# Delta-net layer with attention and experts: six barrier-separated stages of a pair rewritten as one program of four interleaved units

## The diff under test

The three stage functions are replaced by one, `delta_net`, under a single barrier. A unit is half the tokens and half the heads (6 heads, 24 systems of two samples); four units follow each other at a distance of 13 marks, 12 of them convolution blocks. On every engine the instruction order is made by `merged`, which draws from several streams by their marks; the scan of unit u lies at the marks of unit u+1. Keys, products, inverses and values have two buffers each. The convolution has one bank pair, the rest of a unit's products share a ring of two banks, and the scan has four banks, in which gate products, output transposes and the projection also take their turn. The substitution runs on GpSimd alone, on 128 partitions; VectorE turns the blocks back in place of TensorE. Inverse and query-key products are held as 64 columns, and solving takes a 64x64 matmul for each sample. The wait for the output stores goes from the next turn's start to the end of the experts.

```diff
+def merged(*streams):
+    waiting = [[next(s), s] for s in streams]
+    while waiting:
+        first = min(waiting, key=lambda w: w[0])
+        mark = next(first[1], None)
+        if mark is None:
+            waiting.remove(first)
+        else:
+            first[0] = mark
+P = 13
+HU = 6
+SU = HALF * HU
+def delta_net(nc, t):
+    kqT, kd, pp, tt, v = ([p.sb(f"{n}{b}", sh) for b in range(2)] for n, sh in (
+        ("kq_T", [128, HALF, 3, 2, 128]), ("k_end", [128, HALF, 3 * 128]), ("qk", [128, HALF, HU, CK]),
+        ("inverse_T", [128, SU, CK]), ("v", [128, HALF, HU, DV])))
...
+    cv = p.ps("conv_ps", [128, 2, 512])
+    tb = [p.ps(f"work_ps{b}", [128, 512]) for b in range(2)]
+    ks = [p.ps(f"ks{b}", [128, 512]) for b in range(2)]
+    us = [p.ps(f"us{b}", [128, 512]) for b in range(2)]
...
+        ring += [(B + 8.30, "sel", u, 0), (B + 11.30, "x1", u, 0), (B + 11.70, "y1", u, 0), (B + 11.75, "y1", u, 1),
+                 (B + 12.30, "x2", u, 0), (B + 12.35, "x2", u, 1), (B + 12.80, "y2", u, 0), (B + 12.85, "y2", u, 1)]
...
+    def when(g):
+        return P * (g // HALF + 1) + P / HALF * (g % HALF)
...
+            def convolutions():                                   # TensorE
+                for u in range(UNITS4):
+                    for b in range(12):
+                        yield P * u + b - (2.0 if u == 0 and b == 0 else 0.0)
+                        k, start = 12 * u + b, at(u)[0] * CK
+                        if k:
+                            pe.wait_ge(conv_done, 3 * k)
+                        w = weight_block(u, b)
+                        for s in range(2):
+                            m = pe.matmul(cv[:, s, 0:PAD + N], t.w[:, w * 128:(w + 1) * 128],
+                                          t.hT[:, s, start:start + PAD + N], start=True, stop=True)
+                        m.then_inc(conv_ps, 1)
...
+            def solve(g):                                         # TensorE
...
+                for r in range(2):
+                    for k in range(3):
+                        for s in range(2):
+                            m = pe.matmul(us[r][rows2[s], k * DV:(k + 1) * DV], tt[u % 2][rows2[s], c * HU + 2 * k + r, :],
+                                          v[u % 2][rows2[s], c, 2 * k + r, :], start=True, stop=True)
+                    m.then_inc(u_ps, 1)
...
+            def scan():                                           # TensorE
+                for g in range(CHUNKS):
+                    W = when(g)
+                    yield W
+                    if not fresh(g):
+                        state_products(g)
+                    yield W + 0.1
+                    gate_products(g)
+                    yield W + 0.9
+                    solve(g)
+                    readings(g)
+                    yield W + 1.3
+                    updates(g)
+                    yield W + 1.35
+                    outputs(g)
+                    if g:
+                        yield W + 1.9
+                        turned(g - 1)
+                        yield W + 2.3
+                        projected(g - 1)
...
+            merged(gates(), convolutions(), local(), scan())
...
+            def inverses():                                       # GpSimd
...
+                    for j in range(BASE - 1):
+                        yield P * u + 8.6 + 0.13 * j
...
+                        link(g_.tensor_tensor(o, bc(a16[:, j + 1:, :, j:j + 1], *ish), bc(t16[:, j:j + 1, :, 0:w], *ish), ALU.mult))
+                        link(g_.tensor_tensor(T, T, o, ALU.subtract))
+                    yield P * u + 10.9
+                    g_.wait_ge(flip_ok, 2 * (u + 1))
+                    for dst, turned in ((tt32, ttT), (tn32, tnT)):
+                        g_.tensor_tensor(dst[:, :, :].rearrange("p g (b i) -> p g b i", b=2),
+                                         bc(turned[:, :, 0:SU].rearrange("p i g -> p g i").unsqueeze(2), 128, SU, 2, BASE),
+                                         bc(t.parity[:, :].unsqueeze(1).unsqueeze(3), 128, SU, 2, BASE),
+                                         ALU.mult).then_inc(blocks_ok, 1)
...
         with nc.Fori(0, PAIRS) as i:
+            start_pair(nc, t, src, i)
+            delta_net(nc, t)
             with ExitStack() as a:
-                start_pair(nc, t, src, i)
-                for half in range(2):
-                    project_keys(nc, t, half)
-                    with ExitStack() as b:
-                        t.tt = sb(f"inverse_T_{half}", [128, SYS, 128], c=b)
-                        t.v = sb(f"v_{half}", [128, HALF, NH, DV], c=b)
-                        invert_systems(nc, t, half)
-                        scan_chunks(nc, t, half)
```

More of the change, by code:

```diff
@@ L344, in project_keys @@
[L344 to L349, removed]
+    xs = p.sb("x_first", [128, SU, 32])
+    ot = p.sb("o_tile", [128, 2, HU, DV])
+    osq = p.sb("o_sq", [128, HU, DV])
+    oT = p.sb("o_T", [128, HU, 128])
+    ov = p.sb("o_var", [128, HU])
+    gt = p.sb("gate", [128, HU, DV])
@@ new lines, in delta_net, with bank, emptied @@
+    ring.sort()
+    place = {job[1:]: n for n, job in enumerate(ring)}
+    def bank(kind, u, n):
+        return tb[place[kind, u, n] % 2]
+    def emptied(eng, kind, u, n):
+        k = place[kind, u, n]
+        if k < 2:
+            return
+        _, kind, u, n = ring[k - 2]
+        if kind == "seg":
+            eng.wait_ge(exp_done, 3 * u + n + 1)
+        elif kind == "tok":
+            eng.wait_ge(tok_done, 6 * u + n + 1)
+        elif kind == "v":
+            eng.wait_ge(v_done, 6 * u + n - 5)
+        elif kind == "key":
+            eng.wait_ge(key_done, 9 * u + n + 1)
+        elif kind == "kk":
+            eng.wait_ge(kk_used, 6 * u + n + 1)
+        elif kind == "sel":
+            eng.wait_ge(a16_ok, u + 1)
+        elif kind == "x1":
+            eng.wait_ge(x1_ok, u + 1)
+        elif kind == "y1":
+            eng.wait_ge(y1_ok, 3 * u + (1 if n == 0 else 3))
+        elif kind == "x2":
+            eng.wait_ge(x2_ok, 2 * u + n + 1)
+        else:
+            eng.wait_ge(y2_ok, 4 * u + 2 * (n + 1))
@@ L353, in _ @@
         def _(pe):
[L354 to L399, removed]
@@ L401, in _, with gates @@
-            if first:
+            def gates():
+                yield -3.0
                 for c in range(TILES):
-                    m = pe.matmul(sk[0][:, c * 2 * NH:(c + 1) * 2 * NH], t.hS[:, c, :], t.wgb[:, :], start=True, stop=True)
+                    m = pe.matmul(ks[0][:, c * 2 * NH:(c + 1) * 2 * NH], t.hS[:, c, :], t.wgb[:, :], start=True, stop=True)
                 m.then_inc(z_ps, 1)
-            convolve(0)
-            if first:
+                yield 0.02
                 pe.wait_ge(g_ok, 3)
@@ L412, in _ @@
                           start=True, stop=True).then_inc(stat_ps, 1)
[L413 to L428, removed]
+            def convolutions():
+                for u in range(UNITS4):
+                    for b in range(12):
[8 more added lines that the diff above has]
+                        m.then_inc(conv_ps, 1)
@@ new lines, in segment, with tokens @@
+            def segment(u, n):
+                o = bank("seg", u, n)
+                pe.wait_ge(seg_rhs, 3 * u + n + 1)
+                emptied(pe, "seg", u, n)
+                pe.matmul(o[:, :], t.later[:, :], seg[:, :, :, :].rearrange("p c h i -> p (c h i)"), start=True, stop=False)
+                pe.matmul(o[:, :], t.identb[:, :], t.negm[:, :], start=False, stop=True).then_inc(seg_ps, 1)
+            def tokens(u, b):
+                kind = "tok" if b < 6 else "v"
+                o = bank(kind, u, b)
+                pe.wait_ge(silu, 12 * u + b + 1)
+                emptied(pe, kind, u, b)
+                for c in range(HALF):
+                    m = pe.transpose(o[:, c * 128:(c + 1) * 128], sl[:, b % 2, c, :, :].rearrange("p s t -> p (s t)"),
+                                     t.ident[:, :])
+                m.then_inc(tok_ps if b < 6 else v_ps, 1)
@@ new lines, in key, with products @@
+            def key(u, m):
+                n, k = divmod(m, 3)
+                o = bank("key", u, m)
+                pe.wait_ge((kn_done, qn_done, qg_done)[k], 3 * u + n + 1)
+                emptied(pe, "key", u, m)
+                for c in range(HALF):
+                    last = pe.transpose(o[:, c * 128:(c + 1) * 128], (kn, qn, qg)[k][:, c, :, :].rearrange("p h d -> p (h d)"),
+                                        t.ident[:, :])
+                last.then_inc(key_ps, 1)
+            def products(u, m):
+                n, r = divmod(m, 2)
+                o, K = bank("kk", u, m), kqT[u % 2]
+                pe.wait_ge(key_done, 9 * u + 3 * n + 2)
+                emptied(pe, "kk", u, m)
+                for c in range(HALF):
+                    for s in range(2):
+                        last = pe.matmul(o[rows2[s], c * 128:(c + 1) * 128], K[rows2[r], c, n, 0, rows2[s]],
+                                         K[rows2[r], c, n, :, rows2[s]], start=True, stop=True)
```

(159 more changed lines are left out.)

1173 lines of the change are left out of this document (483 added, 690 removed).

## What the kernel has to compute

```python
q, k, v = (silu(causal_conv4(h @ W)) for W in (Wq, Wk, Wv))   # 12 heads, DK = 64, DV = 128
gk = -exp(A_log) * softplus(h @ Wgk + dt_bias); beta = sigmoid(h @ Wb + b_b)
q = l2norm(q) * DK ** -0.5; k = l2norm(k)
def step(S, inp):                       # over the 512 tokens
    qt, kt, vt, bt, gt = inp
    S = S * exp(gt)
    delta = (vt - einsum('bhk,bhkv->bhv', kt, S)) * bt
    S = S + einsum('bhk,bhv->bhkv', kt, delta)
    return S, einsum('bhk,bhkv->bhv', qt, S)
o = rmsnorm(o) * g_norm_weight; g = h @ Wg
x = x + ga * ((o * g * sigmoid(g)) @ Wo)
x = x + gb * ffn(layernorm(x) * (1 + cb) + sb)   # attention and experts, not changed
```

## The kernel as it stood

| what | value |
|---|---|
| measured, median of 3 | 3666.0 us (3658.12 to 3667.01) |
| profiled execution, span | 3656.0 us |
| TensorE busy | 2689.7 us, 74% |
| VectorE busy | 2065.6 us, 56% |
| ScalarE busy | 1470.5 us, 40% |
| GpSimd busy | 1079.8 us, 30% |
| granted TensorE clock, mean | 0.801 of full speed |
| first pair: keys, inversion, scan of half 0 | 49-141, 141-254, 254-341 us |
| first pair: keys, inversion, scan of half 1 | 341-417, 417-530, 530-609 us |

### Its profile

How to read it: one execution, slowest core, us unless ns; L and a number is a source line. 1 busy time by engine, 2 the same in 40 slices (tenths; PEclk the granted TensorE clock), 3 DMA queues, 4 the chain that set the end, 5 groups by cost and what they waited for, 6 DMA issues and landing times. The chain is left out here.

```text
span 3656.0 us, 66549 instructions
## 1 busy us (share of the span) xinstructions
PE 2689.7 (74%) x27967; PEld 1860.8 (51%) x27967; DVE 2065.6 (56%) x3953; ACT 1470.5 (40%) x2089; POOL 1079.8 (30%) x920
## 2 busy tenths in 40 slices
PE   4668657789567866778955785777895578577889
PEld 2556556326346656633644664662363466465235
DVE  4744745744573574474467357447446735735734
ACT  3434424562333443455243343345524334334552
POOL 3514524100352451410045245141004424523000
PEclk7769769899766976888967797688996679778889
DMA  1000000010000000001000000000100000000010
GB/s 49 1 2 1 1 2 1 1 40 1 13 1 3 1 1 2 1 1 39 1 13 0 3 1 1 3 1 1 39 1 13 1 3 1 1 3 1 1 39 6
DMA packets 34627, 26.68 MB, mean 7 GB/s; under 512 B 4990, under 2 KB 33670, under 8 KB 34310
## 3 DMA queue, kind: packets, MB, share of 16 engines
q1 hardware_dynamic: 34310, 22.23, 2.2%
HBM read 20.13 MB, written 2.10 MB: 6 GB/s over the span
## 5 line engine op out<-in xcount | busy, mean ns | idle before, releaser
L308 PE MATMUL ps_inv<-hT,w_kqv 128*128 128x259 f32 x384 | 141.1, 508 | 220.5 <-DVE inverse_T L855 208.5
L855 DVE SCALAR_TENSOR_TENSOR inverse_T<-ps_inv,taps,inverse_T 128x512 f32<-128x512 f32 x288 | 212.5, 750 | 121.2 <-ACT inverse_T L801 113.8
L1500 ACT ACTIVATE probs<-sT_ps 128x1024 f32<-128x1024 f32 x256 | 247.7, 1021 | 79.4 <-PE sT_ps L1463 77.7
L510 DVE SCALAR_TENSOR_TENSOR conv_acc<-conv_ps,taps,conv_acc 128x512 f32<-128x512 f32 x288 | 211.7, 749 | 82.0 <-ACT conv_acc L437 74.3
L1129 DVE SCALAR_TENSOR_TENSOR state<-state,gam_all,us 128x128 f32<-128x128 f32 x336 | 91.8, 343 | 260.1 <-PE us L1014 260.1
L308 PEld LDWEIGHTS ps_inv<-hT,w_kqv 128*128 128x128 f32 x384 | 89.3, 255 | 245.3 <-issue 231.8
L1271 DVE TENSOR_REDUCE row_max<-max_ps 128x1 f32<-128x512 f32 x256 | 164.5, 686 | 67.0 <-PE max_ps L1266 66.4
L1672 ACT ACTIVATE gate_silu<-gate_ps 128x512 f32<-128x512 f32 x144 | 85.5, 597 | 265.1 <-PE up_ps L1639 265.1
L1714 DVE TENSOR_TENSOR hidden<-up_ps,gate_silu 128x512 f32<-128x512 f32 x144 | 99.2, 692 | 153.9 <-ACT gate_silu L1672 153.9
L1588 POOL TENSOR_TENSOR st_c<-st_c,minus_half 128x4 f32<-128x4 f32 x8 | 9.6, 1195 | 595.1 <-DVE st_c L1606 595.1
L609 POOL TENSOR_TENSOR kq_ss<-kq_ss,minus_half 128x16 f32<-128x16 f32 x48 | 139.2, 2899 | 144.2 <-DVE kq_ss L523 143.3
(11 more groups left out here) (332 smaller groups left out, 6746.3 us busy)
## 6 DMA issues: line engine op xcount, KB each, us to landing
gate_up_w<-in_L_ffn_e_gate SPq DMA_DIRECT2D x4, 1024.0 KB, 5.5
gate_up_w<-in_L_ffn_e_up SPq DMA_DIRECT2D x4, 1024.0 KB, 7.9
down_w<-in_L_ffn_e_down SPq DMA_DIRECT2D x8, 512.0 KB, 8.8
x<-in_L_attn_hidden_states SPq DMA_DIRECT2D x8, 256.0 KB, 4.3
out<-h_ffn SPq DMA_DIRECT2D x16, 128.0 KB, 2.5
w_kqv<-in_L_attn_Wv SPq DMA_DIRECT2D x1, 768.0 KB
wg<-in_L_attn_Wg SPq DMA_DIRECT2D x1, 768.0 KB
wo<-in_L_attn_Wo SPq DMA_DIRECT2D x1, 768.0 KB
```

What stands on the lines that cost most here:

```text
L308: return pe.matmul(o, t.w[:, block * 128:(block + 1) * 128], t.hT[:, s, at:at + PAD + HALF * CK], start=True, stop=True)
L510: v.scalar_tensor_tensor(out=ac[:, w, :, :], in0=cv[w][:, :, j:j + N], scalar=t.taps[:, w * NP + n, j:j + 1], in1=ac[:, w, :, :], op0=ALU. ...
L855: v.scalar_tensor_tensor(out=ac[:, n % 2, :, :], in0=cv(n)[:, :, j:j + N], scalar=t.taps[:, 2 * NP + n, j:j + 1], in1=ac[:, n % 2, :, :], ...
L1500: a.activation(pt[:, m % PR, 2 * pair:2 * pair + 2, :], sc[n % RING][:, :, :], ACT.Exp).then_inc(exp_ok, 1)
```

## Forecast, written ahead of the run

No engine full; chains across engines and barriers set the time. Gates 10 + 76 + 3 x 92 + last scan 56 = 418 us a pair against 560, saving 568 us in four, some lost to clock and table loads: 3120 us, range 2960 to 3320.

## On the chip

The kernel now needs 0.52% more time.

The changed kernel takes 3682.4 us (median of 6 runs, 3675.5 to 3691.2) against 3665.5 us before: ratio 1.0052, interval 1.0037 to 1.0067. A gain of 15% was forecast; half a per cent was lost. The profiled execution spans 3675.9 us. Further down, the ratios compare medians of several runs with the old kernel measured beside them (3660 to 3661 us).

What follows compares the result with a forecast made beforehand.

Steps and rivals of the forecast that it cites:

- 76 us alone: A unit with no scan beside it: 36 us of convolution blocks plus 40 us for the rest of its inversion.
- 92 us with a scan: Each of three middle periods, a unit beside the previous unit's scan, waits for each other's heads of line included.
- the 10 us forecast: Gates at the start of a pair, counted once in the sum at 10 us.
- the 3 x 16 us that had been allowed for waits between the streams: Three middle periods taken as 92 us instead of 76, since unit and scan wait for each other's heads of line.
- The scans overlap with the next unit: Without barriers, unit u's products and inversion run beside the scan of u-1; three of five periods hold both.
- One convolution bank makes a block 4.4 us: Each of 12 blocks: matmul about 1 us, start 0.69, three taps of 0.75, hops 0.4, so 4.4 us.
- 36 us for the convolution blocks of a unit ahead of its inversion: In a unit, the inversion begins after block 8, at 4.4 us a block; 36 us of a lone unit's 76.
- 40 us more for the inversion: After block 8, 30 GpSimd steps, expansion and four merges need some 40 us more in static order.
- 56 us for the last scan: A pair's lone last scan: four six-head chunks, serial, about 14 us each, 56 us.
- 84 us of TensorE work for a middle period: TensorE at clock 0.96 in a middle period: 45 us of local stages plus 39 us of scan.
- The length of the old kernel's delta net, first pair: Old kernel's six stages ending at barriers, from 49 to 609 us in the first pair: 560 us.
- The slower outcome: Fixed order makes the streams alternate: 618 us a pair, 58 more than before, about 3900 us; slower given chance 0.03.

## Looking back

### Why the prediction was wrong

The forecast was 3120 us, in a range of 2960 to 3320, on the view that the scans hide beside the next unit's products and that units (half the tokens, half the heads; four in a pair) take 76 us alone and 92 us with a scan. Measured were 3682.4 us, against 3665.5 before.

**The main cause.** The change hides the scans but makes the local work, key products and inversions with their values, longer by as much: from 394 to 522 us in the first pair, 128 us, against 123 us of hidden scan. The fixed instruction order puts all follow-up work of a block (taps, silu, transposes and, after every second key block, key transposes and products) ahead of the next convolution. In one run with that order put into the value blocks of the old kernel, and nothing else, the old kernel rose from 3661 to 3847 us. In the changed kernel, with only the places of the transposes, the scaling of the keys and the key products moved in that order, the time fell to 3452.7 us, 230 us less, on the same engines and with the same buffers. The kernel took 562 us more than forecast; 230 us of them are shown by this run to be the order's. Which step of the forecast holds how much of the rest is told below; what would remove it was not tried.

**Where the sum missed, first pair.** The forecast added up to 418 us, the changed kernel took 582. The four parts up to an inversion took 325 us instead of 4 x 36: 181 us more. The four inversions took 193 us instead of 4 x 40: 33 us more. The last scan took 4 us more. Off these go 6 us by which the gates took less ahead of the first convolution than the 10 us forecast, and the 3 x 16 us that had been allowed for waits between the streams, which the measured lengths hold already; 164 us are left, the difference.

**Step by step.**

- *The scans overlap with the next unit: right.* A unit with no scan beside it took 129.4 us, one with a scan 128.6. With all scans left out (one run) a unit after the first still took 120 to 122 us. The feared alternation did not come. The allowance of 16 us a period for waits between the two streams can't be judged: 7, 5 and 14 us went with the scans, but the units without scans ran at a lower granted clock.
- *One convolution bank makes a block 4.4 us: a mis-sized term.* The estimate ended the chain at the taps, as the bank's release asks. TensorE's next instruction, though, was not the convolution but the transposes of the block whose silu was still to come. A row of the trace shows it idle for 3.80 us ahead of them. A block measured 6.5 us where the four matmuls of its convolution took 1.94 us, at the lower of TensorE's clock levels, and 5.3 us where they took 1.04. The estimate took about 1 us for them, though the trace of the old kernel had 2.06 us in one row. With the transposes moved behind the next convolution a block took 5.2 us at the lower level and 4.2 us at the higher one, so the 4.4 us were right for an order that the kernel did not have.
- *36 us for the convolution blocks of a unit ahead of its inversion: the step that failed.* They took 78 to 84 us. Eight plain blocks were counted; the key groups' own work was not. After every second key block TensorE's order has the key transposes and products ahead of the next convolution, and VectorE's has the scaling of the keys ahead of the taps: the block took 11.8 us instead of 6.5. The segment sums (the decays) at the head of each unit were left out as well: from 15.4 to 21.1 us passed from a unit's first to its second convolution. With the key work moved the two blocks of a group took 13.3 us instead of 17.6, and the part ahead of the inversion 66 to 69 us. That is still 30 us above the forecast; the head of the unit alone takes 11 to 17 us there, where one block of 4.4 us was counted.
- *40 us more for the inversion: too low, by less.* It took 45.5 to 50.7 us, 33 us more in a pair and some 130 us in the kernel. Its substitution on one engine is not what costs: in one run with 28 of its 30 operations left out, 2 us a unit were saved, since value blocks of 6.5 us ran beside them. When those got faster, TensorE waited 6.8 us for GpSimd instead, and the inversion stayed at 46 us.
- *56 us for the last scan: right,* 60 us.
- *Engine totals were no bound.* 84 us of TensorE work for a middle period were taken as nearly the limit, and 93 to 101 us busy in periods of 126 to 134 us were seen. The trace of the old kernel did show two key blocks with their follow-up work at 10 to 13 us. The forecast replaced these measured paces by a chain built from single durations, and left half of the chain out.
- *The length of the old kernel's delta net, first pair,* was read as 560 us, by a window that ended at 609 us; the last scan ran to 625.6. With the right length the forecast would have been lower still.
- *The slower outcome* was put at 3900 us, with the two streams alternating. The measured time is slower than before, as in that case, but by 17 us and by another mechanism: the streams did overlap, and the local work itself grew.

The Trainium skill, in "PSUM — Partial Sum Buffer", section "Engine vs sequencer instructions", says that the queues of ScalarE, VectorE and GpSimd are strict FIFO and that matmuls start and complete in program order. The traces here agree: the taps of a block left the bank at 149.49 us, TensorE stood idle until the silu let it start the transposes at 150.21, and the convolution behind them, which needed the bank alone, started at 151.01; VectorE stood 3.01 us before the scaling, and the taps behind it were ready as that wait ended, 0.06 us earlier, so they lost the 2.4 us of the scaling.

What stays open: what the 46 us of an inversion would come to if its merges ran beside the next unit's first blocks. The work buffers of the inversion are those of the key tokens, so this was not tried. Open is also how much the head of a unit could shrink. In the second unit the taps of the first block ended at 187.6 us and its silu started at 194.5, since ScalarE's order has the decays ahead of it; no run moved them alone.

### What to carry to other kernels

When stages are merged into one program with a fixed order, price a unit by walking each engine's instruction list, and ask of each wait what ready work stands behind it. Follow-up work of block n belongs behind the first instruction of block n+1 or n+2 on every engine it passes. Moving it so was worth 6% here; moving the transposes alone was worth under 2%, and the further move of VectorE's taps ahead of the scaling nothing. Whether an overlap works is best asked by leaving the second stream out: if the period stays nearly as long, the first stream's own chain is what to shorten. Compare the granted clocks as well, since a stream left out can lower them.

### What the runs showed of the hardware that was not expected

With the scans left out the local work ran at a lower clock. The windows of that run, first and second unit (granted clock last but two):

```profile
53.00:182.00 129.00, 77.78 (x1172) 56.98 (x1173) 49.12 (x86) 45.47 (x73) 40.34 (x65) 0.68 0.01 1
182.00:300.00 118.00, 70.97 (x1069) 52.49 (x1068) 45.82 (x74) 39.50 (x61) 39.27 (x64) 0.56 0.01 1
```

The second unit has the clock at 0.56, near the lower of the two levels (1.2 GHz), with TensorE busy 71 of 118 us. The changed kernel, with a scan in the gaps and 93 of 129 us busy, has 0.82 in its second period. With the scans left out most convolutions of four matmuls took 1.94 us, and a plain block 6.6 us; with them many took 1.04 us, and a plain block 5.3. So the scan also gives some of its price back through TensorE's clock, and at the clock of the full kernel a unit alone would be shorter than the 121 us; by how much, no run shows.

The power on GpSimd took 2.90 us for 16 elements a partition in the norms, 1.32 to 1.98 us for 6 in the scans of the changed kernel, and 3.71 us for 12 in those of the kernel before. For comparison, a product of 768 elements a partition took 1.47 us on the same engine. So the power is far dearer than its size suggests, and 12 elements cost more than 16; why, no run here shows.
